# Gated slot attention with a quantized feed-forward layer: ScalarE's last three jobs of a step in another order, and one VectorE copy a step earlier

**Trace summary.** The page is one execution under the profiler, slowest core; times in us unless marked ns, Lnnn a source line. Parts: engine busy times, 40 slices in busy tenths (PEclk is TensorE's granted clock), DMA queues, the critical chain, the costliest instruction groups (busy, mean ns, idle before and its releaser), DMA issues.

```text
span 2007.3 us, 41500 instructions
## 1 busy us (share of the span) xinstructions
PE 1927.6 (96%) x12192; PEld 1627.1 (81%) x12192; DVE 1775.8 (88%) x4096; ACT 1396.5 (70%) x3986; POOL 1334.0 (66%) x2289
## 2 busy tenths in 40 slices
PE   7899999999999999999999999999999999999697
PEld 5688888888888888888888888888888888887586
DVE  5599999999999999999999999999999999998487
ACT  4477777777777777777777777777777777776442
POOL 5367676767677676777677776777676766766343
PEclk8899999999999999999999999999999999999798
DMA  3011110111111111111111111111110111102300
GB/s 78 1 55 26 25 35 14 36 24 33 26 24 26 26 34 23 27 24 32 26 27 23 27 34 24 26 24 33 26 34 15 29 32 23 22 15 51 63 11 32
DMA packets 53645, 58.51 MB, mean 29 GB/s; under 512 B 14896, under 2 KB 44720, under 8 KB 53424
## 3 DMA queue, kind: packets, MB, share of 16 engines
q0 software_dynamic: 9216, 33.56, 11.4%
q1 hardware_dynamic: 44208, 22.29, 4.0%
HBM read 20.19 MB, written 37.75 MB: 29 GB/s over the span
## 4 chain that ended last, share of the span: by engine, by line
PE 82%; POOL 8%; DVE 5%; issue 3%; ACT 1%; DMA 1%; POOLq 0%; DVEq 0%; ACTq 0%
PE proj_ps L718 15%; PE mix_ps L802 11%; PE V_ps L773 10%; PE work_ps L927 8%; PE work_ps L933 7%; PE tr_ps L742 6%; PE V_ps L751 5%; PE work_ps L1569 5%; PE proj_ps L397 4%; PE work_ps L822 3%; PE mix_ps L809 2%; POOL w_lo L370 2%; PE tr_ps L782 2%; PE work_ps L824 2%; POOL qk L618 1%
## 5 line engine op out<-in xcount | busy, mean ns | idle before, releaser
L587 DVE SCALAR_TENSOR_TENSOR conv<-proj_ps,coefs,conv 128x511 f32<-128x511 f32 (+2 forms) x768 | 561.9, 732 | 9.5 <-ACT conv L347 2.6
L298 POOL TENSOR_TENSOR W<-W,tot 128x256 f32<-128x256 f32 x384 | 256.0, 667 | 244.0 <-PE mix_ps L802 243.9
L1053 POOL TENSOR_TENSOR A_lev<-A,masks 128x256 f32<-128x256 f32 x448 | 319.5, 718 | 0.1
L802 PE MATMUL mix_ps<-W,U 128*128 128x128 f32 x1792 | 295.3, 287 | 13.7 <-POOL W L298 8.2
L802 PEld LDWEIGHTS mix_ps<-W,U 128*128 128x128 f32 x1792 | 256.5, 192 | 40.2 <-issue 24.5
L773 PE MATMUL V_ps<-A_lev,UT 128*128 128x128 f32 x1792 | 285.9, 282 | 1.6 <-DVE V_ps L683 1.6
L711 DVE COPY_PREDICATED A<-masks,mix_ps 128x256 f32<-128x256 uint32 x448 | 268.7, 600 | 12.3 <-PE mix_ps L802 12.2
L580 DVE TENSOR_TENSOR wT<-wT,tot 128x128 f32<-128x128 f32 x768 | 233.3, 344 | 40.3 <-DVE U L563 1.8
L773 PEld LDWEIGHTS V_ps<-A_lev,UT 128*128 128x128 f32 x1792 | 237.4, 192 | 23.4 <-DVE V_ps L683 23.2
L356 ACT ACTIVATE th<-conv 128x512 f32<-128x512 f32 x256 | 162.3, 634 | 104.2 <-DVE conv L587 103.0
L718 PE MATMUL proj_ps<-hT_hi,w_hi 128*128 128x512 f32 x512 | 222.9, 435 | 4.5 <-DVE conv L587 2.7
(11 more groups left out here) (200 smaller groups left out, 4774.0 us busy)
## 6 DMA issues: line engine op xcount, KB each, us to landing
head_sum<-y_sb POOLq DMA_DIRECT2D x64, 512.0 KB, 6.5
w_raw<-in_L_attn_Ww SPq DMA_DIRECT2D x16, 128.0 KB, 2.2
w_raw<-in_L_attn_Wq SPq DMA_DIRECT2D x16, 128.0 KB, 2.2
w_raw<-in_L_attn_Wk SPq DMA_DIRECT2D x16, 128.0 KB, 2.3
w_raw<-in_L_attn_Wv SPq DMA_DIRECT2D x16, 128.0 KB, 2.2
wo_raw<-in_L_attn_Wo SPq DMA_DIRECT2D x16, 128.0 KB, 2.0
head_sum<-in_L_attn_hidden_states SPq DMA_DIRECT2D x1, 2048.0 KB, 10.3
acc<-head_sum SPq DMA_DIRECT2D x4, 512.0 KB, 3.9
```

Source lines behind the costliest of these rows:

```text
L298: nc.gpsimd.tensor_tensor(w, w, block_tot(u3.par, lev, 0), ALU.mult).then_inc(W_step, 1)
L587: nc.vector.scalar_tensor_tensor(y_, proj_ps[:, CONV_BANK[i], 0:T - back], filt(u, i, KW - 1 - back), y_, ALU.mult, ALU.add).then_inc(conv ...
L802: last = nc.tensor.matmul(mix_ps[:, half, p * P:(p + 1) * P], Ulev(u3, lev)[:, p * P:(p + 1) * P], after_odd(W[:, p * T // 2:(p + 1) * T / ...
L1053: nc.gpsimd.tensor_tensor(dst, diag_after_odd(lev), mask_cols(lev), ALU.mult)\
```

**Old kernel.**

- time, median of 3 runs: 2008.67 us (lowest 2008.37)
- profiled execution: time, span: 2009.03 us, 2007.3 us
- busy: TensorE, weight load: 1927.6 us (96%), 1627.1 us (81%)
- busy: VectorE: 1775.8 us (88%)
- busy: ScalarE: 1396.5 us (70%)
- busy: GpSimd: 1334.0 us (66%)
- chain of work that ended last: PE 82%, POOL 8%, DVE 5%, issue 3%, ACT 1%, DMA 1%
- granted TensorE clock, mean: 0.984 of full speed

**Reference program.**

```python
q = short_conv(h @ Wq, cq); k = short_conv(h @ Wk, ck)   # 4 taps, then silu
v = short_conv(h @ Wv, cv); w = l2norm(short_conv(h @ Ww, cv))
g = log_sigmoid(h @ Wf1 @ Wf2); beta = sigmoid(h @ Wb)
def step(carry, xs):
    Sk = Sk * gt[:, :, None, :] + k_t[..., :, None] * bw[:, :, None, :]
    Sv = Sv * gt[..., None] + bw[..., None] * v_t[:, :, None, :]
    s = einsum('bhd,bhdm->bhm', q_t, Sk) * SCALE
    a = softmax(s, axis=-1)
    o_t = einsum('bhm,bhmd->bhd', a, Sv)
```

**Patch.** In the program of ScalarE the order at the end of a step was copy of oN, copy of V, tanh of k with its plus-one copy; it becomes tanh of k with its plus-one copy, copy of V, copy of oN. In the program of VectorE the copy of level 4 (the fifth) moves from the step in which its unit is u2, where it stood behind the maximum, to the end of the step before, where its unit is u1; the scaling of level 4 stays where it was.

```diff
@@ ScalarE, end of a step
+                if u1:
+                    tanh(act, u1, 2)
+                if u2:
+
+                    act.wait_ge(V_ps_ready, u2.count(9, 9))
+                    wait(act, s_ps_ready, u2.count(1, 0))
+                    nc.scalar.activation(V[:, :], V_ps[:, :], ACT.Copy).then_inc(V_done, 1)
                 if u3:
                     act.wait_ge(o_ps_ready, u3.count(1, 1))
                     wait(act, onT_ps_ready, u3.count(1, 0))
                     nc.scalar.activation(oN[:, :], work_ps[:, 0, :], ACT.Copy).then_inc(oN_done, 1)
-                if u2:
-
-                    act.wait_ge(V_ps_ready, u2.count(9, 9))
-                    wait(act, s_ps_ready, u2.count(1, 0))
-                    nc.scalar.activation(V[:, :], V_ps[:, :], ACT.Copy).then_inc(V_done, 1)
-                if u1:
-                    tanh(act, u1, 2)
@@ VectorE, start of a step
                 if u3 and not (u1 and u1.h and u1.par == 0):
                     largest(dve, u3)
                 for lev in range(GROWN_EARLY, LEVELS - 1):
-                    if u2:
+                    if u2 and lev == GROWN_EARLY:
+                        scale_U(dve, u2, lev)
+                    elif u2:
                         grow_U(dve, u2, lev)
@@ VectorE, end of a step
                     if u1 and r == 8:
                         scale_U(dve, u1, 3)
+                        copy_U(dve, u1, 4)
```

**Estimate beforehand.** The prediction took TensorE, busy 96% of the span, to bound the kernel. A gain of 3 us from the copy of V plus 1 to 2 us made about 4.5 us, giving 2004 us, range 1990 to 2012 us.

**Outcome.** Run time went up by 0.77%.

With the change the kernel took 2024.44 us (median of 5 runs, 2023.99 to 2028.47) against 2010.38 us before (median of 5): a ratio of 1.0077, 95% interval 1.0062 to 1.0091. It became slower by 0.8%, about 15 us. One of the five runs before was a slow one, 2124.88 us; the ratio compares the fast runs alone.

The account below looks back on a forecast made before the run.

Parts of the forecast that it names:

- The step on ScalarE: At a step's end, the copy of V starts some 0.05 us sooner: 3 us gained over 64 steps.
- the 1 to 2 us that were added for VectorE and GpSimd getting ahead: Gain added because TensorE waits for VectorE's and GpSimd's earlier work only in a few steps.
- The step of 28.6 us: Mid-run, TensorE works through a step of about 28.6 us without a gap worth the name.
- The step that failed: VectorE and GpSimd's qk product get ahead by about 1 us; nothing of TensorE waits there except in a few steps.
- The prediction's strongest way to a slower time: Moved copy, stretched to 0.79 us beside GpSimd's product, delays aN's transposes 0.3 us in 48 steps: up to 14 us more.

**Why the prediction was wrong.**

The prediction was 2004 us, with 1990 to 2012 us as the range; measured were 2024.44 us, above the range, and slower than before where a gain was forecast.

The step on ScalarE held in the main. The prediction put the earlier copy of V at 0.05 us per step and 3 us in all. The third and fourth steps of a head did gain 0.06 to 0.07 us, and with GpSimd's product held back until VectorE had the maximum, the whole change took 2005.80 us (ratio 0.9972): a gain of 5.2 us, where the prediction's sum was about 4.5 us. That the two are so close is in part luck. Only about 0.04 us per step lies ahead of the transposes of V, as foreseen; the rest lies behind them, where the twelve products of the projection took 2.78 us instead of 2.84 us, and why is not shown. And of the 1 to 2 us that were added for VectorE and GpSimd getting ahead, VectorE's move alone showed nothing (0.9999 of the time before). The step of 28.6 us that the prediction named measures 27.84 to 28.34 us before; its sum does not use it.

The step that failed is the next one: that the earlier plus-one copy lets GpSimd's product for qk "get ahead by about 1 us", and that nothing of TensorE waits for that "except in a few steps". An engine that gets ahead does not only finish sooner, it also works beside other instructions. GpSimd's product takes about 1.5 us. Before, it began 1.2 us after the start of the transposes of V in three steps of four, when the maximum had started, and it stretched a copy (0.79 us) and a scaling (0.84 us) that nobody waited for. After, in a head's second step it began 0.28 us before those transposes, beside the scaling of level 3, which then took 1.56 us instead of 0.5 us. The maximum started 1.59 us after the start of those transposes instead of 0.70 us, the exponentials followed, and TensorE stood before the transposes of aN: between 400 and 1850 us of the run it waited there 28 times, 10.5 us in all, against once and 0.6 us before.

The main cause of the slowdown is this meeting of the two halves of the change: GpSimd's product, moved ahead of the maximum by ScalarE's new order, stretches VectorE's work ahead of the maximum, and VectorE's moved copy lengthens that work. ScalarE's order alone measured 1.0008 of the time before, VectorE's move alone 0.9999, both together 1.0077, and both with nothing but GpSimd's product held back 0.9972.

The two parts together cost more than the sum of what each costs because there is slack. With ScalarE's order alone, where the maximum starts 0.7 us after the start of the transposes of V, the exponentials end at 2.93 us, and TensorE comes to the transposes of aN only at 3.27 us: about 0.3 us of delay are free. In the third step of a head the maximum now starts at 0.93 us, 0.24 us later than before, and TensorE loses nothing; in the first step it is 1.31 us, and in the second 1.59 us, and the steps lengthen by 0.38 and 0.58 us. With ScalarE's order alone the maximum started at 0.7 us in the first step and at 1.27 us in the second, which cost 0 and 0.24 us; with both parts the first step is past the slack too, and the second further. Per head that is 0.96 us, and over the run 14.9 us, of which the third and fourth steps give 0.9 us back.

The prediction's strongest way to a slower time came near in its sum (2023 us) and had the right two engines, but its mechanism was off in size and place, so that the nearness is luck: it saw only the moved copy stretched to 0.79 us, 0.3 us of delay in each of 48 steps, less what stands idle. The runs showed a loss in two steps of a head, not three. The copy was stretched, to 0.71 us, in the first and the third, and in the third the slack covered it; in the second and dearest step it was the scaling of level 3, which the diff does not touch. The prediction's range, which ended at 2012 us, left this way out; what else stood ahead of the maximum at the product's new time was not asked.

Which steps are hit goes with what GpSimd has to do before. In the last step of a head it splits most of the next head's weights (2.9 us of work), and its product starts 2.56 us after the start of the transposes of V, behind the maximum as ever; with one split of 0.85 us in the first step and none in the second and third it starts at +0.46, -0.28 and +0.08 us. The last step is safe for another reason as well: there VectorE's program has the maximum ahead of the scaling of level 3 and of the moved copy, in all the kernels, so that neither can delay it. That the lead of GpSimd decides is shown by the run that took it away; that its load sets the times is read from the order of its work, not tried, and it does not tell the second step from the third.

The Trainium skill, page "SBUF — State Buffer", section "Who interferes with whom", says that VectorE and GpSimd share a pair of SBUF ports, that whichever issues first keeps it for its whole instruction and the other fully blocks, that this takes in copies in a two-port mode and `tensor_tensor` with both inputs in SBUF (against a GpSimd instruction that reads SBUF), and that `tensor_reduce` never contends on this chip. The traces agree where they can: GpSimd's product had started first in the steps shown here, the copy went from 0.29 to 0.71 us and the pair of scalings from 0.5 to 1.56 us, while the maximum, which is a `tensor_reduce` out of PSUM, took 0.68 to 0.69 us in every step of the five traces, beside GpSimd's product or not. No row here names the mode in which the copy ran.

**What to carry to other kernels.**

When work is moved forward into an idle gap, follow what it releases: list the instructions on other engines that will start sooner, and ask what they will then run beside. A GpSimd instruction that VectorE collides with belongs where VectorE has slack; here one wait on the maximum turned a loss of 0.8% into a gain of 0.3%. And since a blocked instruction shows here as a longer busy time and not as a wait, compare the mean times of the same instruction by its place in the step; an average over the kernel hides it (this scaling's mean over the whole run went from 344 to 347 ns).

**What the runs showed of the hardware that was not expected.**

- Two VectorE instructions in a row were both held up: the two scalings, 0.49 us together when alone, took 1.56 us beside the two halves of GpSimd's product, as if the engines took turns (which the merged rows do not show). GpSimd's pair kept its time, 1.48 us against 1.49 us before.
- Neither half of the change costs anything that matters alone (1.0008 and 0.9999), and together they cost 0.8%. Judging the two parts by their times alone would have cleared both.
